# An attention and expert layer: the first pass writes its scaled, transposed inputs to DRAM for the row loop, with half-tile transposes and new row orders

## What was changed

The scaled transposed inputs `xt1` get a second buffer and are stored in DRAM (`inputs_t`); the row loop loads them straight into `xt_f`, four rows deep. `inputs_transposed`, `inputs_scaled`, `norm_row`, `normalise` and the table are gone. The transposes of the tokens and of the router weights are each issued as two halves of 64 partitions, as those of the probabilities are already. The difference of the two best logits is made on GpSimd, and one tanh takes it. The tokens are normalised as x * rstd + (-mean * rstd). `bias_row` is split from `output`. The PSUM banks are dealt out anew, and every engine has a new order. Head 0 is normalised on VectorE; it was on ScalarE.

```diff
-        SC_BANK = (B[6], B[4], B[5], B[7])
-        PT_BANKS = (psum[:, 0:2], psum[:, 2:4])
+        SC_BANK = (B[7], B[6], B[0], B[3])
+        PT_BANKS = (psum[:, 4:6], psum[:, 1:3])
...
-        PE_LAG, ACT_LAG, DVE_LAG, POOL_LAG, SP_LAG = 5, 5, 4, 6, 7
+        PE_LAG, ACT_LAG, DVE_LAG, POOL_LAG, SP_LAG = 4, 4, 5, 5, 7
...
+                if on[3]:
+                    for q in range(PAIRS):
+                        till(sp, xt1_s, PAIRS * n[3] - PAIRS + 1 + q)
+                        sp.dma_start(one(xt_pairs, PAIRS * (n[3] - 1) + q), xt1[:, (off - 3) % 2, q])\
+                            .then_inc(xt1_moved[(off - 3) % 2], 16)
...
-                    till(sp, xn_s, n[0])
-                    sp.dma_start(xin[:, off % 4], one(x_row, n[0] + 3)).then_inc(x_in[off % 4], 16)
+                    till(sp, xtlo_s, n[0])
+                    sp.dma_start(xt_f[:, off % 4], one(xt_pairs, 2 * j + off // 2 + 2)[:, off % 2 * L:(off % 2 + 1) * L])\
+                        .then_inc(xt_in[off % 4], 16)
...
-                def inputs_transposed(k):
-                    till(pe, xn_s, n[k])
-                    for t in range(T):
-                        mm = transpose(XT_BANK[:, t * P:(t + 1) * P], xn[:, (off - k) % 2, t])
-                    mm.then_inc(xt_ready, 1)
...
                 def tokens_transposed(k):
-                    till(pe, tn_s, n[k])
+                    till_alone(pe, tn_s, n[k])
                     for t in range(T):
-                        mm = transpose(TT_BANK[:, t * P:(t + 1) * P], tn[:, (off - k) % 2, t])
+                        for half in range(2):
+                            part = slice(half * HALF, (half + 1) * HALF)
+                            mm = nc.tensor.transpose(TT_BANKS[:, half, t * HALF:(t + 1) * HALF],
+                                                     tn[part, (off - k) % 2, t], ident[part, part])
...
-                    transpose(WT_BANK[:, 0:P], w3[:]).then_inc(wT_ready, 1)
+                    for half in range(2):
+                        part = slice(half * HALF, (half + 1) * HALF)
+                        mm = nc.tensor.transpose(WT_BANKS[:, half, 0:HALF], w3[part], ident[part, part])
+                    mm.then_inc(wT_ready, 1)
...
-                def inputs_scaled(k):
-                    till(act, xt_ready, n[k])
-                    till(act, xthi_s, n[k] - 2)
-                    till(act, xtlo_s, n[k] - 2)
-                    nc.scalar.activation(xt_f[:, (off - k) % 2], XT_BANK[:, 0:L], ACT.Identity, bias=bet[:], scale=gam[:])\
-                        .then_inc(xtf_s, 1)
...
-                    for t in range(T):
-                        last = nc.scalar.activation(th_g[:, t:t + 1], top[:, t, 1:2], ACT.Tanh,
-                                                    bias=top[:, t, 0:1], scale=-1.0)
-                    last.then_inc(thg_s, 1)
+                    nc.scalar.activation(th_g[:], gap[:], ACT.Tanh).then_inc(thg_s, 1)
...
-                if on[1]:
-                    V.tensor_copy(ln_table[:, bass.ds(GR * (n[1] - 1), GR), :],
-                                  ln1[:, 1 - par].rearrange("p r k t -> p r (k t)")).then_inc(tab_s, 1)
...
+                def logit_gap(k):
+                    till(pool, thg_s, n[k] - 1)
+                    till(pool, top_s, n[k])
+                    Q.tensor_tensor(gap[:], top[:, :, 0], top[:, :, 1], ALU.subtract).then_inc(gap_s, 1)
```

More of the change, by code:

```diff
@@ L73, in metaformer_kernel @@
         B = [psum[:, k] for k in range(8)]
-        SC_BANK = (B[6], B[4], B[5], B[7])
-        PT_BANKS = (psum[:, 0:2], psum[:, 2:4])
[L77 to L80, removed]
-        V_BANK = B[6]
[L82 to L89, removed]
+        SC_BANK = (B[7], B[6], B[0], B[3])
+        PT_BANKS = (psum[:, 4:6], psum[:, 1:3])
+        Q_BANK = B[7]
+        K_BANK = B[6]
+        U_BANK = B[2]
+        V_BANK = B[6]
+        AT_BANK = B[2]
+        WO_BANK = B[5]
+        TT_BANKS = psum[:, 4:6]
+        WT_BANKS = psum[:, 0:2]
+        WB_BANK = B[0]
+        EC_BANK = (B[1], B[4])
+        EA_BANK = (B[3], B[6])
+        EB_BANK = (B[0], B[7])
         ident = sb("ident", [P, P])
@@ L130, in metaformer_kernel @@
         ln1 = sb("ln1", [P, 2, GR, 2, T])
-        xt1 = sb("xt1", [P, PAIRS, 2 * L])
+        xt1 = sb("xt1", [P, 2, PAIRS, 2 * L])
         pb = sb("pb", [P, 2, 2 * L])
-        xin = sb("xin", [P, 4, T, D])
         xres = sb("xres", [P, 4, T, D])
-        ln_row = sb("ln_row", [P, 2 * T])
-        xn = sb("xn", [P, 2, T, D])
-        xt_f = sb("xt_f", [P, 2, L])
+        xt_f = sb("xt_f", [P, 4, L])
         xt = [sb("xt_hi", [P, 2, L], F32R), sb("xt_lo", [P, 2, L], F32R)]
@@ L154, in metaformer_kernel @@
         ve2 = sb("ve2", [P, T])
+        neg_mean = sb("neg_mean", [P, T])
         rstd2 = sb("rstd2", [P, T])
+        nmr = sb("nmr", [P, T])
         tn = sb("tn", [P, 2, T, D])
@@ L160, in metaformer_kernel @@
         topi = sb("topi", [P, T, 8], U32)
+        gap = sb("gap", [P, T])
         th_g = sb("th_g", [P, T])
@@ L198, in metaformer_kernel @@
         pb_moved = sems("pb_moved", 2)
+        xt1_moved = sems("xt1_moved", 2)
         mt_ready = sem("mt_ready")
@@ L203, in metaformer_kernel @@
         nb_s = sem("nb_s")
-        x_in = sems("x_in", 4)
+        xt_in = sems("xt_in", 4)
         stored = sems("stored", 2)
@@ L267, in metaformer_kernel @@
         xr_in = sems("xr_in", 4)
-        lnrow_s = sem("lnrow_s")
-        xn_s = sem("xn_s")
         rstd2_s = sem("rstd2_s")
+        nmr_s = sem("nmr_s")
+        gap_s = sem("gap_s")
         xtlo_s = sem("xtlo_s")
@@ L292, in till_alone, with halves, halves_of @@
             eng.nop(nofuse=True)
+        def halves(ap):
+            return ap.rearrange("p (t k j) -> p k t j", k=2, j=HALF)
+        def halves_of(pair):
+            return pair[:, :, 0:T * HALF].rearrange("p k (t j) -> p k t j", j=HALF)
         def one(ap, r):
@@ L318, in group_tile @@
             return (xg[:, (off - lag) % 4, row, t], ln1[:, par, row, 0, t:t + 1], ln1[:, par, row, 1, t:t + 1])
-        FIRST_LOGITS = 0
-        FIRST_TOKENS = 3
-        FIRST_EXPERTS = 4
+        FIRST_LOGITS = 1
+        FIRST_EXPERTS = 3
         FIRST_OUTPUT = 3
-        PE_LAG, ACT_LAG, DVE_LAG, POOL_LAG, SP_LAG = 5, 5, 4, 6, 7
+        PE_LAG, ACT_LAG, DVE_LAG, POOL_LAG, SP_LAG = 4, 4, 5, 5, 7
         def drive2(eng, step, lag, peeled=0):
@@ L371, in rest @@
                 for r in range(4):
-                    sp.dma_start(xin[:, r], x_row[r]).then_inc(x_in[r], 16)
-                for r in range(4):
                     sp.dma_start(xres[:, r], x_row[r]).then_inc(xr_in[r], 16)
@@ L396, in step1 @@
                     bias_of_groups(0, EARLY)
+                if m == GROUPS:
+                    sp.wait_ge(xt1_moved[0], 16 * PAIRS)
+                    for r in range(4):
+                        sp.dma_start(xt_f[:, r], xt_pairs[r // 2][:, r % 2 * L:(r % 2 + 1) * L]).then_inc(xt_in[r], 16)
+                if on[3]:
[3 more added lines that the diff above has]
+                            .then_inc(xt1_moved[(off - 3) % 2], 16)
                 if on[4]:
@@ L405, in _ @@
             bias_of_groups(EARLY, GROUPS)
+            for par in range(2):
+                sp.wait_ge(xt1_moved[par], 16 * PAIRS * GROUPS // 2)
             def step2(j, off, i):
@@ L449, in step1 @@
                         till(pe, xt1_s, PAIRS * n[2] - PAIRS + 1 + q)
-                        nc.tensor.matmul(B[off % 2][q * WB_COLS:(q + 1) * WB_COLS, :], wb[:], xt1[:, q],
+                        nc.tensor.matmul(B[off % 2][q * WB_COLS:(q + 1) * WB_COLS, :], wb[:], xt1[:, off % 2, q],
                                          start=True, stop=True).then_inc(pb_ready, 1)
@@ L565, in attend, with bias_row @@
                     mm.then_inc(pv_ready[pair], 1)
+                def bias_row(k):
+                    nc.tensor.matmul(WO_BANK[:, 0:T * D], ones2[:], bo2[:], start=True, stop=False)
                 def output(k):
                     till(pe, gated_s, n[k])
-                    nc.tensor.matmul(WO_BANK[:, 0:T * D], ones2[:], bo2[:], start=True, stop=False)
                     for a in range(T):
@@ L606, in step2 @@
                     pe.wait_ge(eb_lo, 1)
-                if on[1]:
[L608 to L616, removed]
+                if on[3]:
+                    turn(1, (ttlo_s, n[3] - 1), (pT_s[0], n[2] - 1), (pT_s[2], n[2] - 1), (x1_s, n[3] - 1))
+                    bias_row(3)
@@ L622, in step2 @@
[L622 to L645, removed]
+                    turn(1, (ya_s[1], n[4] - 1), (lgt_s[2], n[0] - 1), (lgt_s[3], n[0] - 1), (v_s_s, n[1] - 1),
@@ L652, in step2 @@
+                    project_gates(1)
+                if on[3]:
+                    output(3)
+                if on[4]:
+                    turn(2, (lgt_s[6], n[0] - 1), (lgt_s[7], n[0] - 1), (ya_s[0], n[4] - 1))
+                    experts(EA_BANK[0], 0, 0, EXC * D, ea_ready[0], 4)
+                if on[1]:
```

(244 more changed lines are left out.)

81 lines of the change are left out of this document (13 added, 68 removed).

## The program it belongs to

```python
xl = _layernorm(_ln_c(x), gamma, beta)       # two layer norms
q = xl @ Wq * C ** (-0.5);  k = xl @ Wk;  v = xl @ Wv
dpa = jnp.einsum('nsqhc,nsvhc->nsqvh', k, q) + 1e9 * (mask - 1.0)
attention = jax.nn.softmax(dpa + (xl @ Wb)[:, None], axis=3)   # pair bias: needs all 256 rows first
out = einsum('nsqvh,nsvhc->nsqhc', attention, v) * sigmoid(xl @ Wu + bu)
x = x + (out.reshape(n, s, s, H * C) @ Wo + bo) * mask[..., None]
t = _ln_t(x)                                 # tokens
top_p, top_i = top_k(softmax(t @ router_w + router_b), 2)      # normalised to sum 1
x = x + sum_k top_p[k] * (t @ expert_w[top_i[k]] + expert_b[top_i[k]])
```

## The kernel as it stood

| | |
|---|---|
| median of 3 runs | 3463.82 us |
| the profiled execution, its time | 3467.12 us |
| its span, mean granted TensorE clock | 3465.3 us, 0.992 |
| busy: TensorE, VectorE, ScalarE, GpSimd | 97%, 85%, 93%, 85% |
| ScalarE: one of the two router gates, L775 | 0.24 us (38.1 us / 160) |
| VectorE: one normalisation of a head, L980 | 0.61 us (48.6 us / 80) |
| GpSimd: the inputs of a row normalised, L1172 | 0.88 us (70.8 us / 80) |

### Profiler output for the unedited kernel

How to read it: one execution, slowest core, us unless ns; L and a number is a source line. 1 busy time by engine, 2 the same in 40 slices (tenths; PEclk the granted TensorE clock), 3 DMA queues, 4 the chain that set the end, 5 groups by cost and what they waited for, 6 DMA issues and landing times. The chain is left out here.

```text
span 3465.3 us, 129528 instructions
## 1 busy us (share of the span) xinstructions
PE 3369.7 (97%) x33796; PEld 2882.1 (83%) x33796; DVE 2949.4 (85%) x13540; ACT 3238.1 (93%) x9601; POOL 2957.3 (85%) x5348
## 2 busy tenths in 40 slices
PE   6879999999999999999999999999999999999997
PEld 2348888888888888888888888888888888888886
DVE  8968888888888888888888888888888888888885
ACT  7979999999999999999999999999999999999995
POOL 7857888888888888888888888888888888888887
PEclk9989999999999999999999999999999999999998
DMA  6520111101111111111111111111111111001110
GB/s 199 179 71 28 32 32 32 30 30 30 31 32 32 32 32 32 32 32 32 32 32 32 32 32 32 32 32 32 32 32 32 32 32 31 30 31 31 32 33 15
DMA packets 148515, 138.41 MB, mean 40 GB/s; under 512 B 14660, under 2 KB 147704, under 8 KB 148344
## 3 DMA queue, kind: packets, MB, share of 16 engines
q1 hardware_dynamic: 148472, 137.92, 13.0%
HBM read 103.26 MB, written 34.60 MB: 40 GB/s over the span
## 5 line engine op out<-in xcount | busy, mean ns | idle before, releaser
L741 ACT ACTIVATE prob<-prob,neg_max 128x256 f32<-128x256 f32 x2048 | 1022.9, 513 | 1.1 <-DVE neg_max L967 1.1
L967 DVE CUSTOM_DVE_ANT_0 prob<-bank,neg_bias 128x256 f32<-128x256 f32 x2048 | 779.6, 418 | 247.1 <-PE bank L532 244.6
L1054 DVE TENSOR_TENSOR Y<-bank,wt 128x384 f32<-128x384 f32 (+1 forms) x1536 | 735.6, 506 | 27.2 <-PE bank L470 14.2
L749 ACT ACTIVATE prob<-prob,rsum 128x256 f32<-128x256 f32 x1536 | 703.4, 513 | 0.0
L1235 POOL TENSOR_TENSOR Y<-Y 128x512 f32<-128x512 f32 x512 | 661.0, 1291 | 0.0
L758 ACT COPY pT<-bank 128x512 f32<-128x512 f32 x1024 | 526.0, 600 | 131.3 <-PE bank L547 129.5
L470 PE MATMUL bank<-we_hi,tt_hi 128*128 128x384 f32 (+1 forms) x1536 | 541.8, 353 | 1.1 <-ACT pT L758 1.0
L561 PE MATMUL bank<-pT,v_s 128*64 128x256 f32 x4096 | 501.7, 387 | 0.1
L470 PE MATMUL bank<-we_lo,tt_hi 128*128 128x384 f32 (+1 forms) x1536 | 491.9, 320 | 0.0
L470 PE MATMUL bank<-we_hi,tt_lo 128*128 128x384 f32 (+1 forms) x1536 | 491.0, 320 | 0.0
L741 ACT ACTIVATION_READ_ACCUMULATOR prob<-prob,neg_max 128x1 f32 x2048 | 417.1, 204 | 0.0
(11 more groups left out here) (130 smaller groups left out, 10354.1 us busy)
## 6 DMA issues: line engine op xcount, KB each, us to landing
xg<-in_x_dram SPq DMA_DIRECT2D x32, 1024.0 KB, 5.7
xin<-in_x_dram SPq DMA_DIRECT2D x256, 128.0 KB, 2.0
xres<-in_x_dram SPq DMA_DIRECT2D x256, 128.0 KB, 2.1
out_dram<-outb SPq DMA_DIRECT2D x256, 128.0 KB, 1.9
pair_bias<-pb SPq DMA_DIRECT2D x128, 8.0 KB
neg_bias<-pair_bias SPq DMA_DIRECT2D x1, 896.0 KB, 5.3
stage_e<-in_L_ffn_expert_w_dram SPq DMA_DIRECT2D x1, 512.0 KB, 7.1
mask_q<-in_L_conv_mask_dram SPq DMA_DIRECT2D x1, 256.0 KB, 2.9
```

Of the source, the lines that this page charges most:

```text
L741: nc.scalar.activation(prob[:, (off - k) % 2, h, a], prob[:, (off - k) % 2, h, a], ACT.Exp, scale=-1.0, bias=neg_max[:, (off - k) % 2, h, ...
L749: last = nc.scalar.activation(prob[:, (off - k) % 2, h, a], prob[:, (off - k) % 2, h, a], ACT.Copy, scale=rsum[:, (off - k) % 2, h, a:a + 1])
L967: V.tensor_tensor_reduce(prob[:, (off - k) % 2, h, a], SC_BANK[h][:, a * L:(a + 1) * L], neg_bias[:, h, a], 1.0, 0.0, ALU.add, ALU.min, ne ...
L1054: V.tensor_tensor(Y[:, (off - k) % 2, t, first * D:(first + num) * D] .rearrange("p (e c) -> p e c", e=num), bank[:, 0:num * D].rearrange( ...
```

## Forecast, written ahead of the run

TensorE was taken to bound the row loop, at 12.0 us a row after the change. 3464 less 108 for the loop plus 8 for the first pass gave 3364, shaded to 3360 us, range 3280 to 3440.

## On the chip

The edit cost 3.5% of the run time.

The changed kernel takes 3586.24 us (median of 4; 3583.5 to 3588.34) against 3463.26 us before: 1.0354 times as long, 95% interval 1.0338 to 1.037, or 123 us more. Its profiled span is 3586.1 us at a mean granted clock of 0.994.

A forecast was written before the change was run, and what follows sets the result against it.

The forecast's parts named there:

- VectorE takes one head's normalisation, 0.6 us, and comes to 11.3 us a row: Row loop: VectorE gains one of ScalarE's three normalisations, 0.6 us, reaching 11.3 us a row, below TensorE's 12.0 us.
- the strongest way to a slower kernel: Row loop: VectorE at 11.3 us meets new waits, row 12.5 us; first pass 15 us longer; near 3510 us; slower 0.11.
- what the new orders might add: Row loop: the engines' new orders may save or add stalls; the prediction counted none.
- TensorE at 12.0 us a row, 0.42 us less: Row loop: TensorE stays the bound at 12.0 us a row after losing about 0.42 us (0.31 + 0.32 - 0.2).
- the forecast 108: Row loop: 0.42 us of TensorE saved a row, over 256 rows, is 108 us.
- the two terms: TensorE, a row: input transposes removed, 0.31 us; token and weight transposes as six halves, 0.2 us instead of 0.32.
- ScalarE at 10.2 us a row: Row loop: ScalarE loses a 0.57 us scaling, a 0.24 us gate and a normalisation, from about 11.9 to 10.2 us.
- The first pass, 8 us dearer: First pass: DMA-bound by doubled bytes, some 20 us longer; larger store packets and the table copy leaving VectorE soften it to 8.

## Afterwards

### Why the prediction was wrong

The prediction was 3360 us (3280 to 3440), faster; the kernel took 3586 us against 3463 us. The main cause: in 253 of the 256 rows, the second of VectorE's two normalisation instructions for head 0, which the change moved there from ScalarE, stands still until an addition on GpSimd is over, and takes 1.45 us instead of 0.35 us. The added time makes VectorE the bound. With that addition cut from 512 to 16 columns the changed kernel took 3388.5 us, 198 us less; with the same cut in an equal addition that runs beside no such instruction it took 3585.7 us. With one swap in VectorE's order that keeps the two apart, and all work done, it took 3393.8 us, 2.0% less than before the change (this is called the swapped kernel below). With head 0's normalisation moved back to ScalarE it took 3447.1 us.

The failing step was the sentence that VectorE takes one head's normalisation, 0.6 us, and comes to 11.3 us a row, so that TensorE at 12.0 us stays the bound. 0.6 us was the price of that operation where it stood before, beside GpSimd instructions of 0.22 us each (342 to 353 ns for every one of 160). In its new place the two normalisations of a row cost 2.37 us together and not 1.2, and VectorE came to 12.3 us of a row of 12.87. Where the clash was taken away VectorE had 11.3 to 11.4 us a row, the number forecast. The prediction named VectorE as the strongest way to a slower kernel, but looked for the cause in waits of the new orders, not in a neighbour on another engine; in its sum it set what the new orders might add at nothing, and that is where the 1.1 us came in.

The Trainium skill has the rule, in "SBUF — State Buffer", section "Who interferes with whom": VectorE and GpSimd share one pair of SBUF ports, a `tensor_scalar` of VectorE may take it in a two-port mode, and "Whoever issues first gets the shared pair for the whole instruction; the other fully blocks". The traces agree: in the changed kernel the addition started 4 to 9 ns before the instruction that stood still, and that one ended 0.15 us behind it. Whether VectorE stops GpSimd in turn stays unclear: GpSimd's small negation of the mean begins 0.25 us into the normalisation of head 2 both with head 0 on ScalarE and in the swapped kernel, and takes 384 ns (median) in the one and 194 ns (median, up to 387) in the other. That it is the port, and not something else the two share, no run here shows by itself.

Point by point:

- TensorE at 12.0 us a row, 0.42 us less: 0.31 us for the transposes of the inputs, and the three whole transposes of tokens and weights as six halves for 0.2 us in place of 0.32. Once the clash was gone the row was 12.10 us (12.46 before): 91 us of loop in place of the forecast 108. That this comes so near is in part luck. From the first of the six halves to the experts' first matmul 0.48 us pass in the swapped kernel (0.58 us in the changed one), so that by the prediction's own counting the two terms give 0.15 us and not 0.42. The other 0.2 us of the 0.36 that the row lost were not in the sum. They go with fewer stalls: TensorE's weight loads stood idle 1.53 us a row before, 2.16 us in the changed kernel and 1.41 us in the swapped one; no run splits this further.
- ScalarE at 10.2 us a row. It came to 10.9 us (0.847 of 12.87), which still did not bind. The prediction took the removed work off by the time of its groups, 1.7 us, and ScalarE's busy time fell by 1.0. Its instructions overlap in the trace: before the change its groups between 1500 and 2500 us add up to 1182 us, while it is busy 956 us.
- The first pass, 8 us dearer. The forecast was that the stores would make it 10% longer, some 20 us, softened to 8. The 10% was near and the softening was not there: a group took 6.8 us in place of 6.1, and the first row's inputs began to be split on GpSimd at 231.0 us, against 207.8 us without the stores. The whole kernel took 20 us less without them (3566.2 us). But before the change that first split came at 221.9 us, after GpSimd had stood idle for 10.0 us until ScalarE's scaled inputs were there; in the changed kernel they are loaded instead. So the stores cost 23 us at this point, and the rest of the change gave 14 us back, which was not in the sum: 9 us net, near the forecast 8 only by luck. The tokens of the first row came 12 us later, though, and 17 us in the swapped kernel; this and 3 us behind the last row are what the forecast lacks beside the loop. What delays them there was not tried.

In sum: 3463, less 91 for the loop, plus 20 for both ends, gives 3392, where the swapped kernel took 3394; with 192 for the clash, 3584, where the changed one took 3586.

### What to carry to other kernels

The price of an instruction read from a trace holds only beside the neighbours that it had there, those on other engines too. Before VectorE is given an operation like this one, from SBUF to SBUF, look at what GpSimd runs in that moment, above all at what VectorE's instruction just ahead releases there; here a swap of two steps was worth 192 us of 3586. In the trace of a kernel that disappoints, look at the shortest, median and longest duration of a line before its mean: a stall of this kind is printed as busy time, and no list of waits names it.

### What the runs showed of the hardware that was not expected

- GpSimd, busy only 77% of the time in the row loop and named in no wait of VectorE's normalisations, set the kernel's time: cutting 1.07 us of its work at one place gave 198 us, cutting as much at another gave nothing.
- GpSimd normalises 128x128 tokens in 452 ns as x * rstd + shift and took 800 ns as (x - mean) * rstd, in 512 instructions each that spread over no more than 14 ns. The operand count is the same. In the kernel before, the normalisation of the inputs, 128x128 too, already took 452 ns as x * scale + shift beside the 800 ns of the tokens. Which part of the form does it was not tried.
